# Sigmoid attention in plain float32 on half-array tiles, query chunk outermost, with the mixture woven into it

## The chip, the core and the metric

The kernel runs on one core of a Trainium2 chip. Its engines run side by side, each in its own program order, and meet at semaphores: TensorE (PE in the profile, with its weight loads as PEld), VectorE (DVE), ScalarE (ACT), GpSimd (POOL) and SyncE (SP), which issues most transfers. The metric is the device time of one execution in microseconds, as the median of three runs.

## What is computed

Five layers over 2 sequences. Image tokens (1024) pass a retention layer, text tokens (128) a small polynomial embedding; joined they are 1152 tokens of width 64 a sequence. Then come a masked softmax attention, a routed feed-forward with per-group weights, a sigmoid attention with 8 heads, and a mixture of 8 experts of which each token takes two. The change lies in the last two, and these are cut from the reference, simplified:

```python
# sigmoid attention, x: layer norm of h, (2, 1152, 64), 8 heads, F = 64
q, k, v = (heads(x @ W) for W in (Wq, Wk, Wv))
p = sigmoid(einsum('bhqd,bhkd->bhqk', q, k) * F ** 0.5)
h = h + relu(merge(p @ v) @ Wo)
# mixture, x: layer norm of h
w = top2(softmax(x @ router.T))          # renormed over the two
h = h + x + sum(w[e] * (gelu(x @ w1[e] + b1[e]) @ w2[e] + b2[e]) for e in range(8))
```

The scale is that of the kernels. No maximum and no sum is needed over a row of weights, so the heads' outputs add up freely. Query and key weights are merged ahead into one 64x64 matrix a head, and value and output weights into another.

## The kernel before

All is written out by hand in one block an engine (`@block.tensor`, `@block.vector` and so on), so each engine's order is the order of its code, and every dependence is a counting semaphore. Tensors on the chip are views of a few big ones (`halves`, `big`, `mid`, `raw1`, `raw2`, `tmp`, and `ps`, the eight PSUM banks).

- **Stages.** a (retention, to about 51 us), c (softmax attention, to 141), d (routed feed-forward, to 190), e (sigmoid attention, to 553.6), f (mixture, to the end).
- **Two halves of a number.** From stage c on, an operand is split into a rounded part (type fp32r) and its rest. `x_hl` holds both for the normed tokens, one above the other on 128 partitions. `product` (L383, L384) multiplies it with the rounded part and with the rest of the other operand, `product_w` (L390, L391) does it with a split weight as the stationary operand. The split of the merged weights is POOL's work (L312, L314, and copies at L322); DVE splits the normed tokens (L417 scaling, L421 cast, L424 subtraction).
- **Stage e.** A step is one block of 128 keys against one chunk of CH = 384 queries, for the two heads of a pair. `scores` (L383, L384) fills two banks, ACT's `pair_weights` (L1400) makes the sigmoid of both heads in one operation of 768 columns and writes to a ring of 6, and `pv` (L812) multiplies the values with it in plain f32: 64 value columns a head, so the two heads lie in the two column halves of the array. Order of the loops: head pair, sequence, key block, query chunk. Three banks collect the three chunks, DVE adds them to `acc` (L1168) once a pair and sequence. PE takes two steps at a time: `scores` of n + 2 and n + 3, then `pv` of n and n + 1. Of 216 steps, 162 run in a hardware loop over three pairs, the last 54 are written out.
- **Units.** The left side of the scores for a head and a chunk, `unit` (L390, L391), goes between the steps, one every four; DVE splits it (L1148, L1150). 48 in all, 6 of them ahead of the first step.
- **Lead-in of e.** Transposes of the normed tokens (L463), 18 value products of 512 columns, whose results ACT (L1385) and DVE (L1160) copy, and the first units.
- **Stage f.** `output` (L789) brings the sum of the heads back to token rows, `add_tiles` (L1186) adds it to h, a layer norm follows (L402 to L424, with POOL's power -0.5 at L305), then transposes, `router`, 22 small DVE operations for the two best experts (`gates`, L1229 to L1252) with the exponentials on ACT (L1392), `first_layer` (L390, L391) with gelu on ACT (L1417), the weights of the experts transposed (L869) and spread over partitions (L878), `weigh` on DVE (L1261), `second_layer` (L890, L892), a copy on ACT (L1431), `result` (L904) and `finish` (L1268). The first outputs, transposes and the router's first part are placed in the last 27 steps of stage e; the rest follows it. Two transfers write h.
- **POOL early.** `add_shared` (L334) adds the shared weights to the routed ones in 8 operations of 2048 columns, the first five once the first 40 groups are loaded, the others once the last 24 are.

## Time and profile before

| | us |
|---|---|
| median of three runs | 601.02 (599.93 to 603.77) |
| span of the profiled execution | 599.1 |
| PE busy | 544.8 |
| PE weight loads busy | 359.8 |
| ACT busy | 256.6 |
| DVE busy | 234.6 |
| POOL busy | 83.7 |

The profile comes from one execution. A matmul of plain f32 appears in it as two records of MATMUL (and two of LDWEIGHTS), one of fp32r as one. A record's length holds its way through the array, so records in a row overlap: what one costs is the distance of the starts. "x8" merges eight records of one line. A bracket gives the idle time ahead and who ended it.

### The profile page before, as it was taken

How to read it: one execution, taken by the hardware profiler on the slowest of the kernel's cores; microseconds unless marked ns; L12 is line 12 of the kernel's file. 1: busy time of each engine (PE TensorE's matmuls, PEld its weight loads, DVE VectorE, ACT ScalarE, POOL GpSimd, SP SyncE). 2: the span in 40 equal slices, each digit the busy share in tenths (PEclk: the TensorE clock that was granted, in tenths of full speed). 3: DMA queues.
4: the chain of work that ended last, by engine and by line, in shares of the span. 5: the costliest groups of instructions: out<-in, count | busy, mean ns of one | idle time of the engine just before them, and what ended most of it. 6: DMA issues, size and time to landing. Idle time of an engine off the chain costs nothing.

```text
span 599.1 us, 8272 instructions
## 1 busy us (share of the span) xinstructions
PE 544.8 (91%) x2960; PEld 359.8 (60%) x2960; DVE 234.6 (39%) x440; ACT 256.6 (43%) x396; POOL 83.7 (14%) x54
## 2 busy tenths in 40 slices
PE   5998196976999999999999999999999999998796
PEld 4645184543988666656666666665665666665563
DVE  7775737584637621212112211211222121335743
ACT  4001332433224654444545445544444544456760
POOL 1000897044202200100000000000000000020100
PEclk9999575996999999999999999999999999999999
DMA  8933331000000000000000000000000000000001
GB/s 323 278 108 102 101 96 54 1 1 1 1 1 19 0 2 1 0 1 1 0 0 0 0 0 0 0 0 0 0 0 1 2 0 1 1 0 1 1 2 39
DMA packets 14409, 17.03 MB, mean 28 GB/s; under 512 B 3936, under 2 KB 12400, under 8 KB 14320
## 3 DMA queue, kind: packets, MB, share of 16 engines
q1 hardware_dynamic: 14320, 16.69, 9.2%
q8 instruction: 16, 0.26, 0.2%
q14 instruction: 9, 0.07, 0.0%
q0 software_dynamic: 64, 0.00, 0.0%
HBM read 16.10 MB, written 0.59 MB: 28 GB/s over the span
## 4 chain that ended last, share of the span: by engine, by line
PE 81%; DVE 11%; ACT 3%; issue 2%; DMA 1%; POOL 1%; SPq 0%; DVEq 0%; ACTq 0%; POOLq 0%
PE ps L812 25%; PE ps L383 17%; PE ps L384 14%; PE ps L390 4%; PE ps L700 3%; PE ps L544 2%; PE ps L391 2%; DVE mid L1081 2%; PE ps L622 2%; PE ps L463 2%; PE ps L890 1%; DVE halves L424 1%; DVE small L1093 1%; PE ps L655 1%; DMA plain<-w_plain 1%
## 5 line engine op out<-in xcount | busy, mean ns | idle before, releaser
L1400 ACT ACTIVATE big<-ps 128x768 f32<-128x768 f32 x216 | 163.7, 809 | 173.2 <-PE ps L384 172.9
L383 PE MATMUL ps<-halves 128*128 128x384 f32 (+1 forms) x464 | 164.9, 355 | 2.4 <-ACT big L1400 1.6
L812 PE MATMUL ps<-big 128*64 128x384 f32 x864 | 163.0, 499 | 0.0
L384 PE MATMUL ps<-halves 128*128 128x384 f32 (+1 forms) x464 | 157.6, 340 | 0.0
L383 PEld LDWEIGHTS ps<-halves 128*128 128x128 f32 x464 | 87.2, 188 | 43.2 <-ACT big L1400 33.6
L1148 DVE CAST halves<-ps 128x384 fp32r<-128x384 f32 x48 | 26.7, 557 | 197.8 <-PE ps L391 194.4
L812 PEld LDWEIGHTS ps<-big 128*64 128x64 f32 x864 | 52.5, 136 | 65.7 <-issue 48.2
L384 PEld LDWEIGHTS ps<-halves 128*128 128x128 f32 x464 | 87.3, 188 | 1.3
L390 PE MATMUL ps<-halves,w_hi 128*128 128x384 f32 (+1 forms) x92 | 40.6, 441 | 11.5 <-DVE halves L953 5.4
L390 PEld LDWEIGHTS ps<-halves,w_hi 128*128 128x128 f32 x92 | 18.6, 202 | 42.9 <-issue 36.5
L305 POOL TENSOR_TENSOR stat<-stat 128x9 f32<-128x9 f32 (+2 forms) x11 | 15.6, 1420 | 155.1 <-DVE stat L414 155.1
L334 POOL TENSOR_TENSOR big<-big,plain 128x2048 f32<-128x2048 f32 x8 | 36.5, 4604 | 0.4 <-DMA big<-w_route 0.3
L391 PE MATMUL ps<-halves,w_lo 128*128 128x384 f32 (+1 forms) x92 | 33.9, 368 | 0.0
L1168 DVE TENSOR_TENSOR big<-ps,big 128x384 f32<-128x384 f32 x24 | 13.4, 557 | 48.8 <-PE ps L812 48.2
L463 PE MATMUL ps<-plain,halves 128*128 128x128 f32 x72 | 13.5, 335 | 20.4 <-DVE halves L424 19.9
L1356 ACT ACTIVATE mid<-ps,small 128x1152 f32<-128x1152 f32 (+7 forms) x18 | 16.0, 889 | 36.8 <-DVE small L1093 36.8
L318 POOL COPY big<-mid 128x1152 f32 (+1 forms) x8 | 9.2, 1150 | 157.6 <-PE ps L812 145.5
L700 PE MATMUL ps<-mid,big 128*128 128x108 f32 x256 | 29.3, 275 | 0.4 <-ACT mid L1366 0.4
L700 PEld LDWEIGHTS ps<-mid,big 128*128 128x128 f32 x256 | 29.0, 192 | 0.6 <-issue 0.6
L622 PE MATMUL ps<-mid 128*64 128x512 f32 (+3 forms) x72 | 19.3, 605 | 9.2 <-DVE mid L1081 8.2
L1150 DVE TENSOR_TENSOR halves<-ps,halves 128x384 fp32r<-128x384 f32 x48 | 26.8, 557 | 1.7
L463 PEld LDWEIGHTS ps<-plain,halves 128*128 128x128 f32 x72 | 10.3, 171 | 25.7 <-issue 22.6
(179 smaller groups left out, 520.8 us busy)
## 6 DMA issues: line engine op xcount, KB each, us to landing
big<-w_route SPq DMA_DIRECT2D x64, 128.0 KB, 2.1
mid<-gamma_t SPq DMA_DIRECT2D x8, 512.0 KB, 8.4
raw<-x_stack SPq DMA_DIRECT2D x4, 256.0 KB, 3.4
big<-w_factors SPq DMA_DIRECT2D x1, 960.0 KB, 17.6
out<-raw SPq DMA_DIRECT2D x2, 288.0 KB, 2.7
plain<-w_plain SPq DMA_DIRECT2D x1, 489.5 KB, 5.7
raw<-w_stack SPq DMA_DIRECT2D x1, 388.0 KB, 12.7
big<-w_late SPq DMA_DIRECT2D x1, 256.0 KB, 3.7
```

The costliest lines, as they stand in the source:

```text
L334: pool.tensor_tensor(w, w, plain[:, K_WS:K_WS + WG].unsqueeze(1).broadcast_to([P, DG, WG]), ALU.add)\
L383: pe.matmul(dst, stationary, moving_hi, start=True, stop=False)
L384: m = pe.matmul(dst, stationary, moving_lo, start=False, stop=True)
L390: pe.matmul(dst, w_pair[0], moving, start=True, stop=False)
L391: m = pe.matmul(dst, w_pair[1], moving, start=False, stop=True)
L463: m = pe.transpose(bank(tr_bank(st, n), i * P, (i + 1) * P), split[:, t0 + i, :].bitcast(F32), ident)
L622: m = pe.matmul(ps[r * D:(r + 1) * D, 6 * BANK:6 * BANK + k * P], vs[n % 3], pc_tiles[n % 3][:, r, 0:k, :], start=(j == 0), stop=(j == J - ...
L700: m = pe.matmul(bank(n % 4, g * GT, (g + 3) * GT).rearrange("p (r t) -> p r t", r=3), wr[:, c * DG + g, l, :], hid[l][:, o + g * GT:o + (g ...
L812: m = pe.matmul(ps[hd * D:(hd + 1) * D, c * BANK:c * BANK + CH], v_cur[b][:, j, hd * D:(hd + 1) * D], pe_ring[:, n % RING, hd, :], start=( ...
L1148: dve.tensor_copy(hi, src).then_inc(s("e_hi"), 1)
L1150: dve.tensor_tensor(g_lo[b][:, hd, cols], src, hi.bitcast(F32), ALU.subtract).then_inc(s("e_proj_read"), 1)
L1400: act.activation(pe_ring[:, n % RING, :, :], ps[:, o:o + 2 * BANK].rearrange("p (h t) -> p h t", h=2)[:, :, 0:CH], ACT.Sigmoid, scale=floa ...
```

## The change

- **Plain f32.** The splits of stages e and f go: POOL's split of the merged weights with its copies, DVE's casts and subtractions, the lower halves of `x_hl`. The norms of e and f write their result twice side by side (`x2` in `xs`), so that the transpose `x_t` holds the same 64 rows in both partition halves. The router and expert weights come in by a transfer of their own.
- **Scores** of a step are two matmuls with 64 rows each (L762): head 0 in the upper row half of the array, head 1 in the lower, each to its own bank. Values (L780) stay two matmuls in the column halves. Units, value products and both expert layers use quarters, 64 rows by 64 columns.
- **Query chunk outermost.** Steps run over sequence, chunk, head pair, key block. A chunk's 36 steps (WIN) over all four pairs collect in one bank, so `acc` is written once a chunk. There are 24 units, each for both heads of a pair and a chunk.
- **Tanh.** sigmoid(s) = (1 + tanh(s/2))/2. The ring holds tanh, `chunk_output` adds the sum of all values (`v_sum`, made from the summed tokens), and `half_id2` halves at the transposition. Ring of 4; the weights of step n wait for `pv` of n - 4.
- **Mixture woven in.** While PE works on chunk k it does the mixture of chunk k - 1 at fixed steps i of the window (`mixture`). Only the last chunk's stands behind the attention, in series. In the first window nine value products, the transposes and the value sum of the second sequence take that place (`late_values`).
- **Exponentials on POOL** as e to a power (24 columns a chunk), so that ACT needs no other table than that of gelu and tanh. In the lead-in it shares the nine value copies with DVE. h is written in six transfers.
- All steps are written out; there is no hardware loop in stage e.

```diff
+        UNITS = K * PAIRS
+        STEPS = UNITS * J
+        WIN = PAIRS * J
...
+        UNIT_AT = (3, 12, 21, 31)
+        V_AT = (5, 7, 9, 14, 16, 18, 23, 25, 27)
...
-            pool.tensor_copy(w_hi[:, W_EM:NWM], raw1[:, 0:NWM - W_EM]).then_inc(s("merged_hi"), 1)
-            pool.wait_ge(s("merged_hi"), 1)
-            pool.tensor_tensor(w_lo[:, W_EM:NWM], raw1[:, 0:NWM - W_EM], w_hi[:, W_EM:NWM].bitcast(F32),
-                               ALU.subtract).then_inc(s("merged_lo"), 1)
...
+                pool.wait_ge(s("f_logits"), f + 1)
+                pool.tensor_tensor(gate[1][:, t, :], base_e.unsqueeze(2).broadcast_to([P, KT, ME]), gate[0][:, t, :],
+                                   ALU.pow).then_inc(s("f_exp"), 1)
...
+            def unit(u, banks):
+                b, c, pair = unit_of(u)
+                for r in range(2):
+                    x = x_t[r * D:(r + 1) * D, b * S + c * CH + r * HALF:b * S + c * CH + (r + 1) * HALF]
+                    for hd in range(2):
+                        w = wm[r * D:(r + 1) * D, (2 * pair + hd) * D:(2 * pair + hd + 1) * D]
+                        m = pe.matmul(ps[hd * D:(hd + 1) * D, banks[r] * BANK:banks[r] * BANK + HALF], w, x, start=True, stop=True)
+                m.then_inc(s("e_unit"), 1)
...
-            def scores(step, last=False):
-                b, (j, c) = step // STEPS, order(step, last)
...
-                    product(pe, bank(3 + 2 * (step % 2) + hd, 0, CH), x_hl[:, (b * J + j) * P:(b * J + j + 1) * P],
-                            g_hi[b][:, hd, c * CH:(c + 1) * CH], g_lo[b][:, hd, c * CH:(c + 1) * CH],
-                            s("e_qk") if hd == 1 else None)
...
+                    o = (2 + 2 * (n % 2) + hd) * BANK
+                    x = x_t[hd * D:(hd + 1) * D, (b * J + j) * P:(b * J + j + 1) * P]
+                    m = pe.matmul(ps[:, o:o + CH], x, g_ring[u % GR][hd * D:(hd + 1) * D, :], start=True, stop=True)
+                m.then_inc(s("e_qk"), 1)
...
+                o = acc_banks(n // WIN)[0] * BANK
+                for hd in range(2):
+                    v = v_all[:, t, (2 * pair + hd) * D:(2 * pair + hd + 1) * D]
+                    m = pe.matmul(ps[hd * D:(hd + 1) * D, o:o + CH], v, pe_ring[:, n % RING, hd, :],
+                                  start=first, stop=last, skip_group_check=True)
+                m.then_inc(s("e_pv"), 1)
...
+            def first_layer(f, half, banks):
+                for r in range(2):
+                    u = 2 * half + r
+                    for k in range(2):
+                        w = w_f[r * D:(r + 1) * D, L_F1 + u * P + k * D:L_F1 + u * P + (k + 1) * D]
+                        m = pe.matmul(ps[k * D:(k + 1) * D, banks[r] * BANK:banks[r] * BANK + CH], w, xf[f % 2][r * D:(r + 1) * D, :],
+                                      start=True, stop=True)
+                m.then_inc(s("f_1"), 1)
...
+            def mixture(f, i):
+                X, Y = side_banks(f + 1)
+                if i == 2:
+                    output(f, X)
+                if i == 9:
+                    chunk_transposes(f, Y)
+                if i == 10:
+                    router(f, X)
+                if i == 14:
+                    pe.wait_ge(s("e_g"), (f + 1) * PAIRS + 3)
+                    first_layer(f, 0, (X, Y))
+                if i == 17:
+                    pe.wait_ge(s("f_z"), 4 * f + 2)
+                    first_layer(f, 1, (X, Y))
+                if i == 23:
+                    pe.wait_ge(s("e_g"), (f + 1) * PAIRS + 4)
+                    combine_transposes(f, X)
+                if i in (24, 25, 26, 27):
+                    u = i - 24
+                    if u == 1:
+                        pe.wait_ge(s("f_ct"), f + 1)
+                    if u >= 2:
+                        pe.wait_ge(s("f_hc"), 4 * f + u - 1)
+                    spread(f, u, (Y, X)[u % 2])
+                if i == 29:
+                    second_layer(f, (X, Y))
+                if i == 33:
+                    pe.wait_ge(s("e_g"), min((f + 1) * PAIRS + 5, UNITS))
+                    result(f, X)
...
+                elif i == UNIT_AT[0]:
+                    pe.wait_ge(s("h4"), f + 1)
+                elif i == UNIT_AT[1]:
+                    pe.wait_ge(s("f_logits"), f + 1)
+                elif i == UNIT_AT[2]:
+                    pe.wait_ge(s("f_z"), 4 * (f + 1))
+                else:
+                    pe.wait_ge(s("f_yt"), f + 1)
...
+            for n in range(STEPS):
+                k, i = n // WIN, n % WIN
+                if n % 2 == 0:
+                    if n + 2 < STEPS:
+                        scores(n + 2)
+                        scores(n + 3)
+                    pv(n)
+                    pv(n + 1)
+                if k == 0:
+                    late_values(i)
+                else:
+                    mixture(k - 1, i)
+                u = k * PAIRS + UNIT_AT.index(i) + 1 if i in UNIT_AT else UNITS
+                if u < UNITS:
+                    before_unit(k, i)
+                    unit(u, side_banks(k))
...
+            for f in range(K - 1):
+                X, Y = side_banks(f + 1)
+                u = (f + 1) * PAIRS
+                chunk_output(f)
+                add_tiles(f, X)
+                copy_unit(u + 1)
+                norm_first(dve, "f", f)
+                norm_second(dve, "f", f)
+                copy_chunk(f, Y)
+                gates_start(f, X)
+                copy_unit(u + 2)
+                gates(f)
+                copy_unit(u + 3)
+                copy_combine(f, X)
+                for n in range(ME // 2):
+                    weigh(f, n, (Y, X)[n % 2])
+                fold(f, X)
+                if u + 4 < UNITS:
+                    copy_unit(u + 4)
+                finish(f, X)
...
+                o = (2 + 2 * (n % 2)) * BANK
+                act.wait_ge(s("e_qk"), n + 1)
+                if n >= RING:
+                    act.wait_ge(s("e_pv"), n - RING + 1)
+                act.activation(pe_ring[:, n % RING, :, :],
+                               ps[:, o:o + 2 * BANK].rearrange("p (h t) -> p h t", h=2)[:, :, 0:CH],
+                               ACT.Tanh, scale=0.5 * float(D) ** 0.5).then_inc(s("e_sig"), 1)
...
+                if i in (16, 17, 19, 20):
+                    u = (16, 17, 19, 20).index(i)
+                    hidden(f, u, (X, Y)[u % 2])
+                if i == 31:
+                    second_bank(f, Y)
```

PE in the middle of stage e before: one step's scores for two heads (four fp32r products), two steps of values (L812), a unit, and the next scores.

```order
L383 MATMUL ps<-halves 128x384
L384 MATMUL ps<-halves 128x384
L383 MATMUL ps<-halves 128x384
L384 MATMUL ps<-halves 128x384
L812 MATMUL ps<-big 64x384 x4
L834 REGISTER_ALU
L390 MATMUL ps<-halves,w_hi 128x384
L391 MATMUL ps<-halves,w_lo 128x384
```

PE in the second window after: a unit (L726, quarters), two steps of scores (L762, row halves), two steps of values (L780, column halves), and half of the first expert layer of the chunk before (L813, quarters).

```order
L726 MATMUL ps<-x_t,raw 64x192 x4
L762 MATMUL ps<-big,x_t 128x384 x4
L780 MATMUL ps<-big,mid 64x384 x4
L813 MATMUL ps<-big 64x384 x4
L762 MATMUL ps<-big,x_t 128x384 x4
L780 MATMUL ps<-big,mid 64x384 x4
L813 MATMUL ps<-big 64x384 x4
L762 MATMUL ps<-big,x_t 128x384 x4
L780 MATMUL ps<-big,mid 64x384 x4
```

Four score products a step became two, the unit is four short ones, and the expert layer, which stood behind the attention, stands between values and scores.

PE's last rows before: spreads (L878), second layers (L890, L892) and results (L904) of the last chunks; those of all six lie behind the attention.

```order
L890 MATMUL ps<-mid,raw 64x384 x4
L892 MATMUL ps<-halves,w_b 128x384
L878 MATMUL ps<-halves 128x384 x2
L904 MATMUL ps<-plain,big 128x64 x3
L878 MATMUL ps<-halves 128x384 x2
L890 MATMUL ps<-mid,raw 64x384 x4
L892 MATMUL ps<-halves,w_b 128x384
L878 MATMUL ps<-halves 128x384 x2
L904 MATMUL ps<-plain,big 128x64 x3
L890 MATMUL ps<-mid,raw 64x384 x4
L892 MATMUL ps<-halves,w_b 128x384
L904 MATMUL ps<-plain,big 128x64 x3
```

PE's last rows after: the last values (L780), then the outputs, transposes, router, both layers and result of one chunk.

```order
L780 MATMUL ps<-big,mid 64x384 x4
L788 MATMUL ps<-plain,big 128x64 x3
L795 MATMUL ps<-plain,xs 128x128 x3
L803 MATMUL ps<-big 128x8 x3
L813 MATMUL ps<-big 64x384 x8
L821 MATMUL ps<-plain,halves 16x128 x3
L829 MATMUL ps<-halves 128x384 x4
L837 MATMUL ps<-big,raw 64x384 x8
L846 MATMUL ps<-plain,big 128x64 x3
L849 MATMUL ps<-big,halves 128x64 x3
```

The work of five chunks has left the end, and what stays is one chain.

ACT before, across the end of the attention: weights of the scores, the exponentials (L1392) and gelus (L1417), each with a table load.

```order
L1400 ACTIVATE big<-ps 128x768 x2
L1392 ACT_TABLE_LOAD
L1392 ACTIVATE big<-big 128x96
L1400 ACT_TABLE_LOAD
L1400 ACTIVATE big<-ps 128x768 x3
L1417 ACT_TABLE_LOAD
L1417 ACTIVATE mid<-ps,plain 128x384 x2
```

ACT in the second and third window after: tanh (L1446), gelu (L1454) and a copy (L1458).

```order
L1446 ACTIVATE big<-ps 128x768 [waits e_pv,e_qk] x49
L1454 ACTIVATE big<-ps,plain 128x384 [waits f_1]
L1446 ACTIVATE big<-ps 128x768 [waits e_pv,e_qk]
L1454 ACTIVATE big<-ps,plain 128x384 [waits f_1]
L1446 ACTIVATE big<-ps 128x768 [waits e_pv,e_qk] x2
L1454 ACTIVATE big<-ps,plain 128x384 [waits f_1]
L1446 ACTIVATE big<-ps 128x768 [waits e_pv,e_qk]
L1454 ACTIVATE big<-ps,plain 128x384 [waits f_1]
L1446 ACTIVATE big<-ps 128x768 [waits e_pv,e_qk] x11
```

The table loads are gone and gelus stand between weights: an order that ACT keeps even where the gelu has to wait (`f_1`).

## Rows read from the trace of the kernel before

**Rows 1.** Busy time of the engines, from the page's first part.

```profile
PE 544.8 (91%) x2960; PEld 359.8 (60%) x2960; DVE 234.6 (39%) x440; ACT 256.6 (43%) x396; POOL 83.7 (14%) x54
```

**Rows 2.** Windows: stretch, length, busy us of PE, PEld, DVE, ACT, POOL; clock, DMA.

```profile
187.00:207.00 20.00, 17.72 (x90) 13.55 (x89) 16.20 (x34) 14.01 (x25) 3.68 (x4) 1.00 0.04 14
207.00:553.60 346.60, 345.02 (x1852) 215.17 (x1850) 76.89 (x157) 169.97 (x224) 19.46 (x20) 1.00 0.00 0
553.60:599.10 45.50, 35.94 (x200) 23.96 (x198) 24.27 (x68) 21.69 (x41) 2.05 (x3) 0.98 0.06 14
```

**Rows 3.** Timeline, one pair of steps: start, length, engine, line, operation [idle before].

```profile
302.37 1.51 ACT L1400 ACTIVATE big<-ps 128x768 f32<-128x768 f32 x2 [1.87 <-PE ps L384]
...
302.96 1.51 PE L812 MATMUL ps<-big 128*64 128x384 f32 x8
...
304.40 0.44 PE L383 MATMUL ps<-halves 128*128 128x384 f32 x1
304.69 0.34 PE L384 MATMUL ps<-halves 128*128 128x384 f32 x1
...
305.73 0.34 PE L384 MATMUL ps<-halves 128*128 128x384 f32 x1
306.00 1.19 PE L812 MATMUL ps<-big 128*64 128x384 f32 x6
```

**Rows 4.** Timeline of the last value products and what follows them.

```profile
550.92 2.80 PE L812 MATMUL ps<-big 128*64 128x384 f32 x16
...
553.65 0.45 PE L390 MATMUL ps<-halves,w_hi 128*128 128x384 f32 x1
```

**Rows 5.** Timeline of an output part between values and scores.

```profile
528.45 0.88 PE L789 MATMUL ps<-plain,big 128*128 128x64 f32 x6
...
529.14 0.42 PE L383 MATMUL ps<-halves 128*128 128x384 f32 x1
529.37 0.36 DVE L1186 SCALAR_TENSOR_TENSOR raw<-ps,raw 128x192 f32<-128x192 f32 x1 [1.92 <-PE ps L789]
```

**Rows 6.** Timeline of the tail: a norm, the second gates, the last add.

```profile
556.86 0.35 DVE L402 TENSOR_REDUCE stat<-raw 128x3 f32<-128x192 f32 x1
...
558.67 0.86 POOL L305 TENSOR_TENSOR stat<-stat 128x3 f32<-128x3 f32 x1 [2.97 <-DVE stat L414]
...
564.43 0.20 DVE L1229 TENSOR_REDUCE big<-big 128x6 f32<-128x48 f32 x1 [0.31 <-ACT big L1392]
...
569.36 0.21 DVE L1252 TENSOR_TENSOR halves<-big,halves 128x48 fp32r<-128x48 f32 x1
...
594.80 0.76 DVE L1268 TENSOR_TENSOR raw<-ps,raw 128x576 f32<-128x576 f32 x1 [3.45 <-PE ps L904]
```

**Rows 7.** Groups by line and shape: busy us, mean ns, idle before.

```profile
L305 POOL TENSOR_TENSOR stat<-stat 128x9 f32<-128x9 f32 x6 | 10.8, 1810 | 129.1 <-DVE stat L414 129.1
...
L305 POOL TENSOR_TENSOR stat<-stat 128x3 f32<-128x3 f32 x4 | 3.4, 860 | 19.2 <-DVE stat L414 19.2
```

**Rows 8.** Timeline of POOL and DVE in the early stage.

```profile
67.48 3.82 POOL L314 TENSOR_TENSOR w_lo<-raw,w_hi 128x1536 fp32r<-128x1536 f32 x1
...
67.94 4.84 DVE L424 TENSOR_TENSOR halves<-tmp,halves 128x576 fp32r<-128x576 f32 x2
...
73.95 22.52 POOL L334 TENSOR_TENSOR big<-big,plain 128x2048 f32<-128x2048 f32 x5
...
92.63 3.89 DVE L1081 TENSOR_SCALAR mid<-mid,small 128x64 f32<-128x64 f32 x1
...
97.22 4.15 DVE L1081 TENSOR_SCALAR mid<-mid,small 128x64 f32<-128x64 f32 x1
...
102.21 0.25 DVE L1081 TENSOR_SCALAR mid<-mid,small 128x64 f32<-128x64 f32 x1
```

**Rows 9.** Timeline of the lead-in: stage d's last add, the first values.

```profile
190.31 0.36 DVE L1120 TENSOR_TENSOR raw<-ps,raw 128x192 f32<-128x192 f32 x1
...
207.11 0.54 PE L812 MATMUL ps<-big 128*64 128x384 f32 x2
```

More of the change, by code:

```diff
@@ L13 @@
+import math
 from contextlib import ExitStack
@@ L908, in mixture @@
-            def mixture(steps):
-                for n in steps:
-                    if n < len(FU):
-                        spread(n)
-                    if n >= 4 and n % 4 == 1:
-                        second_layer(n // 4 - 1)
-                    if n >= 4 and n % 4 == 3:
-                        result(n // 4 - 1)
-            first_layer(range(2))
-            pe.wait_ge(s("f_split"), 3)
-            transpose_group(pe, "f", 4)
-            output(4)
-            first_layer(range(2, 4))
@@ new lines, in _ @@
+            pe.wait_ge(s("e_xn"), 1)
+            pe.wait_ge(s("h3"), 3)
+            for g in range(3):
+                transpose_group(pe, "e", g)
+            pe.wait_ge(s("merged"), 2)
+            pe.wait_ge(s("e_xt"), 3)
+            unit(0, (6, 7))
+            for t in range(J):
+                if t >= 3:
+                    values_read(t - 3)
+                values(t, V_PAIR[t % 3])
+            values_read(7)
+            scores(0)
+            values_read(8)
+            scores(1)
@@ L1305, in _ @@
+            f = K - 1
+            chunk_output(f)
+            add_tiles(f, 2)
+            norm_first(dve, "f", f)
+            norm_second(dve, "f", f)
+            copy_chunk(f, 3)
+            gates_start(f, 4)
+            gates(f)
+            copy_combine(f, 3)
+            for n in range(ME // 2):
+                weigh(f, n, (4, 0, 5, 2)[n])
+            fold(f, 6)
+            finish(f, 1)
         @block.scalar
```

724 lines of the change are left out of this document (310 added, 414 removed).

## Prediction

> **What bounds the kernel now.** I read the page's busy times first: PE is busy 544.8 of 599.1 us [rows 1]. The stage windows then show where: from 207.0 to 553.6 PE is busy 345.0 of 346.6 us with the clock at its upper level (granted 1.00, 2.4 GHz), and in the last 45.5 us it is busy 35.9 us [rows 2]. So a microsecond of PE work in the attention costs a microsecond, and only the last stage and the short lead-in from 187 to 207 have holes to win. The timeline of one pair of steps gives the cost inside [rows 3]. Eight value records start at 302.96, the scores at 304.40 and the next values at 306.00: a pair of steps takes 3.04 us, 1.44 for values and 1.60 for scores, while ACT waited 1.87 us before its two weights. Within the scores, the six starts from 304.69 to 305.73 are 0.174 us apart, and 0.29 lies between the first and the second.
>
> Units for the sum, from rows. Sixteen value records take 553.65 - 550.92 = 2.73 us, eight take 1.44, so eight more cost 1.29: two records of 384 columns, one for each head, pass in 0.32 us [rows 3, 4]. What is left of 1.44 is 0.15: 0.05 for the first load of 64 columns and 0.10 to empty the array. The first score start pays 0.11 for a load of 128 columns. So a change of shape costs 0.15 us ahead of 64-column weights and 0.21 ahead of 128-column ones. Short f32 records with 128-column weights cost (529.14 - 528.45)/6 = 0.115 us each [rows 5].
>
> **Scores.** Before, a step has four fp32r records of 0.174 us one behind the other. After, it has two plain matmuls, which I take as two records each like those of the values, one row half of the array for each head. No row shows two row halves at work. The nearest is the column pair of [rows 4]; as it, a pair of steps is 0.21 + 4 x 0.322 = 1.50 for scores and 1.44 for values: 2.94. The upper bound is the same records one behind the other, 4 x 0.322 more (4.23). Below, nothing is faster than 0.32 for two records, unless the 0.36 us of changes go. I take 2.94, as the hardware work has the form of the column pair. 108 pairs: 108 x 0.10 = **10.6 us saved**. ACT's tanh has sigmoid's shape and I price it the same; two weights take 1.51 of 2.94 us, so it stays hidden.
>
> **Rest of the attention before.** From the first pair block (207.11 - 1.60 = 205.5) to 553.65 are 348.1 us [rows 4, 9]. 108 pairs less the last scores are 326.5; the other 21.6 us are 42 units of two fp32r records (0.35 each by [rows 3]), outputs, transposes and one router part.
>
> **Rest of the attention after**, all on PE between pairs:
> - 23 units: 0.15 + two slots of 192 columns, 0.32, = 0.47; 11 us.
> - First window: nine value products of 256 columns (0.58 each), nine transposes, eight tiny sum products, one wait for DVE's copy of the transposes: 8.4.
> - The mixture of five chunks, which stood in the tail. Per chunk: outputs 0.88 (six short records and a change), transposes 0.43, router 0.75, first layer 2 x 0.80, combine transposes 0.43, spreads 1.10 (four of 0.174 and two changes), second layer 1.44, result 1.65 (twelve short records in two shapes); 8.3, times 5 = 41.4.
> - Waits. The unit at step 3 stands right behind the outputs and waits for add_tiles: 0.26 us until DVE begins and 0.36 for it [rows 5], about 0.65 with the way back. The scores behind the first layer's first half wait for a weight that ACT has queued behind a gelu which itself waits for that half; gelu and weight in a row come to 2.4 us where PE has 1.4: about 1.0. Together 1.65 x 5 = 8.2. Behind these waits stand the next pair and so everything.
>
> Sum 69.0. The attention then takes 108 x 2.94 - 1.50 + 69.0 = 385.0 us, **36.9 more than before**.
>
> **Lead-in.** PE now waits for the third h3 before any transpose: DVE's last add ends 190.31 + 0.36 = 190.7 [rows 9]. Nine transposes (1.0), the copies (to 192.9), unit 0, DVE's copy of it and its sum over 1152 columns (1.9), four DVE copies of values of 0.7 (to 198.3; DVE takes 0.36 us for 192 columns and 0.76 for 576 [rows 5, 6], so about 0.56 for 384 and 0.7 for 512), two score steps and the value sum put the first pair block at 201.0 instead of 205.5: **4.5 saved**. Splits and half the values are off this path.
>
> **Early stage.** POOL's split of the merged weights (3.82 us its longest part) and two small copies go. DVE's two subtractions beside it took 4.84 us for what alone is about 1.4, and a 64-column scaling took 3.89 and 4.15 us while POOL's add_shared ran, against 0.25 without [rows 8]. POOL's five adds (22.52 us) now start near 66.9 instead of 73.95, hit the subtractions instead (about 3.7 us later for the second batch, of which 1.9 reaches PE), are done by 89.4 and free the scalings at 92.63 and 97.22; the sixth add still waits for its DMA at 96.8 and catches a later one (2.5). Net 1.9 - 4.1 - 3.9 + 2.5 = **3.6 saved**, with bounds of 0 and 11.9.
>
> **Tail.** Before: 599.1 - 553.65 = 45.5. After, one chunk alone in series, from the last value: chunk_output with its latency 0.8, outputs 1.1, add_tiles 0.5, the norm as from 556.86 to POOL's end at 559.53 2.7 [rows 6], scaling 0.6, transposes 0.5, copy 0.8, router 0.9, two DVE steps 0.6. Then the exponentials on POOL: its pow takes 0.86 us for 3 elements a partition and 1.81 for 9 [rows 7], 0.158 an element, so 24 take about 4.2. Gates 5.0 (22 operations; 564.43 to 569.57 before), combine and its copy 1.3, spread and four weighs 2.7, second layer 1.5, two copies 1.3, result 1.7, finish 0.6, output 3.5 as after 595.56 [rows 6]. That is 30.3, and 31.0 with some matmuls at the lower clock: **14.5 saved**.
>
> **Sum.** 599.1 + 36.9 - 4.5 - 3.6 - 14.5 = 613.4 us of span. The median before stands 1.9 above the span, so 615.3; I predict **615 us**. In words: PE is full in both, the plain scores cost it almost what the split ones did, and filling the holes of the tail is paid with 41 us in a stage that has none.
>
> A rule that speaks against the change: the Trainium skill (TensorEngine Tiling (Array Packing), Key Properties) says that a change of tiling mode drains the engine. The trace agrees for the change between column halves and the full array: 0.27 us lie between the last score start and the first value start where 0.16 is streaming [rows 3]. Without that rule the eight insertions of a chunk would be cheaper by 0.1 each, 4 us in all.
>
> **Rivals.**
> 1. The row halves overlap less well than the column halves. If only the first weight load of the second half is in series, 0.11 a pair, 627. If every load of a slot is, 0.43 a pair: 661. For it: weights have 128 columns per head here and 64 in the values. Against it: single score records hide a 128-column load within 0.174 us. Chances 0.10 and 0.04. The Trainium skill (TensorE: Matmul & The Clock Gate, Measured speedup vs the span model) gives 3.07 times for four row tiles; an estimate at that 77% makes four slots 1.67 us and the kernel some 656. The column pair here shows no such loss.
> 2. The change doesn't do what it says: row halves don't overlap at all. 108 x 1.29 more: 754. No row speaks for it but that none shows it. 0.05.
> 3. The early stage and the waits come out well: POOL and DVE never meet (11.9 instead of 3.6) and the two waits per chunk vanish in slack: 615 - 8.3 - 8.2 = 599, or 607 with one of them. This is within 1% of before. 0.14 together.
> 4. The other side, faster: changes between the two half-array shapes cost nothing, because the next group's loads and first columns run while the last ones leave. A pair is 2.94 - 0.36 = 2.58, 39 us less: 576. It decides from 0.13 us a pair on (601), and from 0.19 on the kernel is more than 1% faster. Against it: the 0.10 us is paid in both directions between values and scores in every pair [rows 3]. 0.05.
>
> **Numbers.** Forecast (606 to 624): 0.62. Range for 8 in 10: 602 to 630, which takes in the first form of rival 1 and half of rival 3. It leaves out 576 to 601, 661 and 754. About 1% (6 us) is what a measurement of this kernel can tell from no change. Faster: 0.05 (rival 4). Within 1%: 0.14. Slower: 0.81.
>
> **What would show it.** After: the start of one value group to the next without an insertion 2.94 us (3.04 before, 3.05 or 3.37 under rival 1, 4.2 under rival 2); two score records of the two heads starting within 0.02 us; first values near 199; attention 385 us and PE still busy over 95% of it; a stall of 0.6 us in front of a unit at step 3 and of 1.0 in front of scores behind the first layer, once in a window; six POOL pows of 24 columns of 4.2 us; a tail of 31 us. It is wrong if the mixture's pieces cost PE much less than 8.3 us a chunk, or if the score pairs differ from 1.50.

## The result and the profile after

| | before | after |
|---|---|---|
| median, us | 602.39 (four runs, 599.93 to 605.61) | 620.15 (four runs, 616.52 to 622.85) |
| span of the profiled execution | 599.1 | 614.6 |
| first value to end of last value | 346.6 | 380.0 |
| tail, from the last value's end | 45.4 | 31.7 |

The ratio is 1.0275, with a 95% interval of 1.0198 to 1.0352: slower, as the interval excludes no change; it leaves open whether it is 2% or more. The quotient of the two medians alone is 1.0295. The forecast was 615, slower; the median lies 5 us above it and inside the range. The attention grew by 33.4 us, the tail gave 13.7 back, and in this pair of profiles the first value product starts 4.2 us earlier, at 202.91 instead of 207.11.

The page after, its busy time and the two matmul groups of a step. The columns of a group are line, engine, operation, shapes, count, then busy us, mean ns, and the idle time ahead.

```profile
PE 551.2 (90%) x3340; PEld 284.2 (46%) x3340; DVE 211.1 (34%) x480; ACT 233.6 (38%) x358; POOL 88.7 (14%) x45
...
L762 PE MATMUL ps<-big,x_t 64*128 64x384 f32 x864 | 170.9, 510 | 3.0 <-ACT big L1446 2.8
L780 PE MATMUL ps<-big,mid 128*64 128x384 f32 x864 | 163.2, 499 | 0.0
```

The windows of the stages after (stretch, length, busy us of PE, PEld, DVE, ACT, POOL; clock; DMA):

```profile
201.40:582.90 381.50, 376.08 (x2335) 159.51 (x2332) 80.84 (x241) 174.53 (x240) 28.01 (x15) 1.00 0.01 2
582.90:614.60 31.70, 14.27 (x66) 8.26 (x66) 11.39 (x40) 2.58 (x5) 5.60 (x3) 0.55 0.02 5
```

They answer to [rows 2]. PE is nearly as full in the attention as it was (98.6% against 99.5%), and the attention is longer. DVE and ACT are far from full there, POOL too. In the tail PE is busy less than half of the time; its mean granted clock there is 0.55, as it stands at the lower level, 1.2 GHz, from 586.2 us on, where the kernel before held the upper level until 597.7.

The timeline of PE in the second window, with both halves of the first expert layer (L813), answers to [rows 3]:

```profile
285.80 1.51 PE L780 MATMUL ps<-big,mid 128*64 128x384 f32 x8
287.24 0.56 PE L726 MATMUL ps<-x_t,raw 64*64 64x192 f32 x8
287.73 1.56 PE L762 MATMUL ps<-big,x_t 64*128 64x384 f32 x8
289.22 1.51 PE L780 MATMUL ps<-big,mid 128*64 128x384 f32 x8
290.66 0.88 PE L813 MATMUL ps<-big 64*64 64x384 f32 x8
291.46 0.92 PE L762 MATMUL ps<-big,x_t 64*128 64x384 f32 x4
292.94 0.92 PE L762 MATMUL ps<-big,x_t 64*128 64x384 f32 x4 [0.56 <-ACT big L1446]
293.78 1.51 PE L780 MATMUL ps<-big,mid 128*64 128x384 f32 x8
295.22 0.88 PE L813 MATMUL ps<-big 64*64 64x384 f32 x8
```

Read by starts, scores take 289.22 - 287.73 = 1.49 us, values 290.66 - 289.22 = 1.44: a pair of 2.93 (2.94 foretold, 3.04 before). A unit costs 0.49, half an expert layer 0.80. From 291.46 to 293.78 the scores take 2.32, that is 0.83 more: the second step's scores wait for a weight that ACT has queued behind a gelu. The other stall stands at the unit behind the outputs:

```profile
269.62 0.88 PE L788 MATMUL ps<-plain,big 128*128 128x64 f32 x6
270.96 0.56 PE L726 MATMUL ps<-x_t,raw 64*64 64x192 f32 x8 [0.45 <-DVE raw L1220]
```

1.34 us pass from start to start. Without the wait it is 0.81 (measured in e6 below), so 0.53 are stall.

### The profile page after: what moved, and what is told of

It reads as the page before. It is cut to its first block, busy times and chain, and to the rows that moved or that the text cites. A ratio compares the mean times of both kernels' runs of the same rounds, so it can differ in the third digit from the quotient of the medians.

```text
span 614.6 us, 8535 instructions
## 1 busy us (share of the span) xinstructions
PE 551.2 (90%) x3340; PEld 284.2 (46%) x3340; DVE 211.1 (34%) x480; ACT 233.6 (38%) x358; POOL 88.7 (14%) x45
## 4 chain that ended last, share of the span: by engine, by line
PE 81%; DVE 10%; issue 3%; ACT 2%; POOL 1%; DMA 1%; POOLq 1%; SPq 0%; ACTq 0%; DVEq 0%
PE ps L762 26%; PE ps L780 25%; PE ps L533 2%; PE ps L688 2%; PE ps L366 2%; PE ps L610 2%; PE ps L367 2%; PE ps L726 2%; PE ps L735 2%; PE ps L837 2%; PE ps L813 1%; PE ps L451 1%; DVE halves L411 1%; POOL stat L316 1%; PE ps L829 1%
## 5 line engine op out<-in xcount | busy, mean ns | idle before, releaser
L1446 ACT ACTIVATE big<-ps 128x768 f32<-128x768 f32 x216 | 164.4, 809 | 176.1 <-PE ps L762 176.1
L762 PE MATMUL ps<-big,x_t 64*128 64x384 f32 x864 | 170.9, 510 | 3.0 <-ACT big L1446 2.8
L780 PE MATMUL ps<-big,mid 128*64 128x384 f32 x864 | 163.2, 499 | 0.0
L762 PEld LDWEIGHTS ps<-big,x_t 64*128 64x128 f32 x864 | 76.0, 186 | 72.4 <-issue 27.0
L780 PEld LDWEIGHTS ps<-big,mid 128*64 128x64 f32 x864 | 52.4, 136 | 97.0 <-issue 77.8
L316 POOL TENSOR_TENSOR stat<-stat 128x3 f32<-128x3 f32 (+2 forms) x13 | 16.3, 1255 | 444.2 <-DVE stat L397 444.2
L1186 DVE COPY big<-ps 128x384 f32<-128x384 f32 x24 | 13.4, 557 | 85.2 <-PE ps L726 85.2
L360 POOL TENSOR_TENSOR big<-small,big 128x24 f32<-128x24 f32 x6 | 25.0, 4164 | 47.7 <-DVE big L1245 47.7
L1454 ACT ACTIVATE big<-ps,plain 128x384 f32<-128x384 f32 x24 | 13.7, 579 | 31.3 <-PE ps L813 31.3
L1130 DVE TENSOR_REDUCE small<-ps 128x1 f32<-128x1152 f32 (+7 forms) x18 | 16.8, 938 | 14.0 <-PE ps L649 13.9
L373 PE MATMUL ps<-halves,w_hi 128*128 128x384 f32 (+1 forms) x20 | 9.9, 493 | 8.9 <-DVE halves L990 5.1
L643 PE MATMUL ps<-halves 128*128 128x512 f32 (+3 forms) x34 | 14.7, 431 | 2.8 <-ACT mid L1408 2.2
L726 PE MATMUL ps<-x_t,raw 64*64 64x192 f32 x192 | 13.7, 356 | 3.4 <-DVE raw L1220 2.3
```

The source lines that it names most:

```text
L316: pool.tensor_tensor(stat[:, 2, t], stat[:, 1, t], stat[:, 3, t], ALU.pow).then_inc(s(st + "_rstd"), 1)
L360: pool.tensor_tensor(gate[1][:, t, :], base_e.unsqueeze(2).broadcast_to([P, KT, ME]), gate[0][:, t, :], ALU.pow).then_inc(s("f_exp"), 1)
L643: pe.matmul(ps[:, o + c0:o + c1], x_hl[:, (b * J + j) * P:(b * J + j + 1) * P], gc_hi[b][:, c0:c1], start=True, stop=False, skip_group_che ...
L726: m = pe.matmul(ps[hd * D:(hd + 1) * D, banks[r] * BANK:banks[r] * BANK + HALF], w, x, start=True, stop=True)
L762: m = pe.matmul(ps[:, o:o + CH], x, g_ring[u % GR][hd * D:(hd + 1) * D, :], start=True, stop=True)
L780: m = pe.matmul(ps[hd * D:(hd + 1) * D, o:o + CH], v, pe_ring[:, n % RING, hd, :], start=first, stop=last, skip_group_check=True)
```

## Experiments

All are variants of the changed kernel, but for the last two. The spread of the early part between executions (last experiment) is larger than some of the effects, so where only one profile was taken I compare the length from the first value product to the end of the last, and the tail. For the changed kernel these are 380.0 and 31.7 us.

### Do the row halves pass side by side?

```diff
-                    x = x_t[hd * D:(hd + 1) * D, ...]
-                    m = pe.matmul(ps[:, o:o + CH], x, g_ring[u % GR][hd * D:(hd + 1) * D, :], ...)
+                    x = x_t[0:D, ...]
+                    m = pe.matmul(ps[:, o:o + CH], x, g_ring[u % GR][0:D, :], ...)
```

> Change: the scores of head 1 are taken from the upper row half as well (rows 0 to 63 of x_t and of the unit), so both heads' products want the same rows of the array; head 1's scores are those of head 0, which is another computation. Number and size of all instructions stay. Theory (two row halves pass side by side, and that is what makes plain float32 scores as cheap as the split ones): the four slots of 0.322 us a pair of steps come one behind the other, 108 x 1.29 = 139 us more, a span near 754 and a score group of 2.78 us in place of 1.49. Rival (something else sets the pace of the score records, such as loads or issue, and the row halves do not matter): within 5 us of the changed kernel's 616.

The span was 754.2 us, the time 756.1. The timeline:

```profile
284.30 1.51 PE L780 MATMUL ps<-big,mid 128*64 128x384 f32 x8
285.74 2.84 PE L762 MATMUL ps<-big,x_t 64*128 64x384 f32 x8
288.51 1.51 PE L780 MATMUL ps<-big,mid 128*64 128x384 f32 x8
```

The same eight records take 2.77 us instead of 1.49. So two row halves pass in the time of one, which the column pair of [rows 4] had only made likely. The kernel's output is wrong in this run, as head 1 gets head 0's scores; number and size of the products stay.

### What does a change of shape cost?

First, twice as many changes:

```diff
-                if n % 2 == 0:
-                    if n + 2 < STEPS:
-                        scores(n + 2)
-                        scores(n + 3)
-                    pv(n)
-                    pv(n + 1)
+                if n + 2 < STEPS:
+                    scores(n + 2)
+                pv(n)
```

> Change: PE takes one step at a time, scores of n + 2 then values of n, so that row halves and column halves alternate twice as often; all else stays. Theory (a change of shape costs 0.15 us ahead of the values and 0.21 ahead of the scores, whatever lies around it): 108 x 0.36 = 39 us more, a span near 653. Rival 4 of the prediction in a weaker form (what is paid is a wait on the semaphore of ACT or a fixed start, and changes of shape cost nothing or little): 615 to 620. A rise well above 39 would say that ACT's weights come on the path, which I do not expect: each still has 1.4 us or more of slack.

The span was 648.1, the time 649.99; from first value to last it is 413.0, 33.0 more. The timeline:

```profile
302.90 0.87 PE L780 MATMUL ps<-big,mid 128*64 128x384 f32 x4
303.70 0.92 PE L762 MATMUL ps<-big,x_t 64*128 64x384 f32 x4
304.55 0.87 PE L780 MATMUL ps<-big,mid 128*64 128x384 f32 x4
305.34 0.88 PE L813 MATMUL ps<-big 64*64 64x384 f32 x8
306.15 0.92 PE L762 MATMUL ps<-big,x_t 64*128 64x384 f32 x4
```

A step costs 0.80 + 0.85; averaged over the undisturbed groups of the run it is 0.796 + 0.846 = 1.64, so two cost 3.28 instead of 2.93: 108 x 0.35 = 38 us more for the changes, and 2 more as the spreads (L829 in the changed kernel) now stand one by one. That only 33 arrive has its reason in the last two rows: the scores behind the expert layer don't wait any more, and nor does the unit, and the two stalls of a window (5 x 1.36 = 6.8 us) are gone.

Then the other way, the same work in other shapes. Scores in quarters:

```diff
-                    m = pe.matmul(ps[:, o:o + CH], x, g_ring[...], ...)
+                    for k in range(2):
+                        x = x_t[hd * D:(hd + 1) * D, (b * J + j) * P + k * D:(b * J + j) * P + (k + 1) * D]
+                        m = pe.matmul(ps[k * D:(k + 1) * D, o:o + CH], x, g_ring[...], ...)
```

> Change: each score product of 64 rows by 128 columns becomes two of 64 by 64 (quarters of the array), same results in the same banks; twice the records in the scores. Theory A (a change costs 0.05 for a load of 64 columns or 0.11 for one of 128, and 0.10 to empty the array): the score group goes from 1.49 to 1.43 us, 108 x 0.06 = 6.5 us less, 608 to 610. Rival B (the cost does not depend on the width of the load): the same time, 616. Rival C (twice the records do not pass four abreast, as only the expert layer's eight records show): a slot costs more than 0.32 us and the time rises by over 10 us.

The median was 610.22, with a ratio to the kernel before of 1.014 (1.0078 to 1.0202); first value to last 369.3, 10.7 less. Theory A has the sign but not the working. The timeline, a unit with the pair behind it and then an undisturbed pair:

```profile
300.53 0.56 PE L726 MATMUL ps<-x_t,raw 64*64 64x192 f32 x8
300.90 1.47 PE L763 MATMUL ps<-big,x_t 64*64 64x384 f32 x16
302.30 1.51 PE L781 MATMUL ps<-big,mid 128*64 128x384 f32 x8
...
307.61 1.52 PE L763 MATMUL ps<-big,x_t 64*64 64x384 f32 x16
309.06 1.19 PE L781 MATMUL ps<-big,mid 128*64 128x384 f32 x6
```

An undisturbed pair went from 2.93 to 2.89 only (309.06 - 307.61 = 1.45 for its scores), 4 us in all; the rest came where quarters now stand beside quarters, a unit (0.38 instead of 0.49) or an expert layer, with the next scores (302.30 - 300.90 = 1.40 instead of 1.49). So it is not the width of the load that matters most, but the shape of the neighbour.

Scores and values in quarters, with a bank for each half of the keys:

```diff
+                for r in range(2):
+                    o = acc_banks(n // WIN)[r] * BANK
+                    for hd in range(2):
+                        v = v_all[r * D:(r + 1) * D, t, (2 * pair + hd) * D:(2 * pair + hd + 1) * D]
+                        m = pe.matmul(ps[hd * D:(hd + 1) * D, o:o + CH], v, pe_ring[r * D:(r + 1) * D, n % RING, hd, :], ...)
...
+                dve.tensor_tensor(acc[f % 2], bank(o[1], 0, CH), acc[f % 2], ALU.add).then_inc(s("e_acc"), 1)
```

> Change: scores as in e3, and values in quarters too: each of the two row halves (64 keys) of a value product adds up in a bank of its own, and DVE adds the two banks once a chunk (one more operation of 384 columns in each chunk). Scores and values then have one shape, and no change of shape is left between them. Theory (the change of shape is what costs 0.15 + 0.21 us a pair): a pair of steps takes 8 x 0.322 = 2.58 us in place of 2.93, 108 x 0.35 = 38 us less, about 5 us given back where DVE's second operation stands in front of the outputs and the unit at step 3; 580 to 586, below the kernel before the change. Rival D (the price is paid at each group's start whatever its shape, for a load that cannot be hidden or for the semaphore): 616 to 622, the pair at 2.93. Rival C: records of quarters cost more, and the time rises above 620.

The median was 585.08 and the ratio 0.9725 (0.9667 to 0.9783): the attention from first value to last is 342.1, 37.9 less. The timeline:

```profile
289.84 1.47 PE L763 MATMUL ps<-big,x_t 64*64 64x384 f32 x16
291.13 1.47 PE L782 MATMUL ps<-big,mid 64*64 64x384 f32 x16
292.42 0.51 PE L726 MATMUL ps<-x_t,raw 64*64 64x192 f32 x8
292.74 1.47 PE L763 MATMUL ps<-big,x_t 64*64 64x384 f32 x16
```

A group starts every 1.29 us, which is sixteen records without any gap; the pair is 2.58, and twice the number of records costs nothing. So the 0.35 us of a pair beyond streaming were the changes: rival D would have left the pair at 2.93. The stall at the unit did not grow, and so the 5 us that I had set aside for DVE's second operation were not needed in the attention. In the tail it does show: from the last value's end to the outputs 1.33 us pass instead of 0.72.

The fourth combination, scores in row halves and values in quarters:

> Change: values in quarters as in e4, scores in row halves of 64x128 as in the changed kernel; the missing one of the four combinations. Measured so far for a pair of steps: row halves and column halves 2.93 us, quarters and column halves 2.84, quarters alone 2.58. Theory (what costs is that the next group has another shape, whichever two they are): 1.29 + 1.29 of streaming, 0.20 ahead of the scores with their load of 128 columns and 0.11 ahead of the quarters, a pair of 2.89 and an attention near 342 + 108 x 0.31 = 375.5 us from first value to last. Rival (the column halves of the values, with 128 rows to a tile, are what costs on both sides): 2.58 to 2.64, an attention of 342 to 349.

First value to last took 374.3, the span was 610.2:

```profile
274.42 1.56 PE L762 MATMUL ps<-big,x_t 64*128 64x384 f32 x8
275.91 1.52 PE L781 MATMUL ps<-big,mid 64*64 64x384 f32 x16
277.36 1.56 PE L762 MATMUL ps<-big,x_t 64*128 64x384 f32 x8
```

The pair is 277.36 - 274.42 = 2.94. The rival falls. My 2.89 was 0.05 low, since it was built on a pair of 2.84 that I had read in the scores' run at a place behind a unit, where it was undisturbed on one side only. The total came out near my 375.5 by luck, because units and expert layers are again cheaper beside quarters. So the four pairs are 2.93, 2.89, 2.94 and, with one shape, 2.58: each of the three pairings of unlike shapes that were run costs 0.31 to 0.36 us a pair.

### Does the woven mixture cost its full length?

```diff
             def first_layer(f, half, banks):
+                if f < K - 1:
+                    pe.sem_inc(s("f_1"), 1)
+                    return
```

and likewise in the other seven functions of the mixture.

> Change: PE's products of the mixture of the first five chunks (outputs, transposes, router, both layers, spreads, result) are left out; PE only raises their semaphores, so that the waits of the other engines and of PE stay in place and DVE, ACT and POOL do all their work on whatever lies in the banks. The output of those chunks is wrong for that reason. Theory (the attention has no holes, so the woven products cost their full length): the attention was 381.3 us; with 7.7 us of products and at least part of 1.3 us of waits less per chunk it is 333 to 343, a span of 566 to 577. Rival (the woven work fills waits for ACT's weights or for semaphores that would stand there anyway): less than 10 us of change, a span over 604.

The window of the attention in this run, to be held against the first one of after:

```profile
203.90:536.30 332.40, 331.99 (x1995) 133.62 (x1993) 79.13 (x239) 172.51 (x239) 28.02 (x15) 1.00 0.01 2
```

380.0 - 332.4 = 47.6 us, 9.5 for each woven chunk, and the span was 567.9. That is the sum of the pieces and the two stalls: outputs 0.81, transposes 0.48, router 0.69, first layer 1.62, combine transposes 0.43, spreads 1.09, second layer 1.45, result 1.62 make 8.2, and 1.36 of stall 9.55. Nothing of the woven work was hidden. Without it the changed attention would be 14.2 us shorter than the one before (332.4 against 346.6). What the weaving alone gave back in the tail was not measured: no kernel was run with the other edits and without it.

### Can the two stalls be had?

```diff
-                if i == 2:
+                if i == 0:
                     output(f, X)
...
-                if i in (16, 17, 19, 20):
-                    u = (16, 17, 19, 20).index(i)
-                    hidden(f, u, (X, Y)[u % 2])
+                for u in {17: (0, 1), 19: (2, 3)}.get(i, ()):
+                    hidden(f, u, (X, Y)[u % 2])
```

> Change: the outputs of a chunk go in at step 0 of the window in place of step 2, one pair of steps ahead of the unit at step 3, and ACT takes the gelus of the first layer two by two behind the weights of steps 17 and 19 in place of one each behind 16, 17, 19 and 20. The same work, other places. Theory (the two stalls of a window, 0.5 us in front of the unit and 0.83 in front of the scores, lie on the path): 5 x 1.33 = 6.7 us less, a span of about 608 at the same early stage, an attention of 374.7 in place of 381.3. Rival (the wait moves on to the next weight or unit, since ACT or DVE have no more slack there): attention above 379.

The median was 612.01, the ratio 1.0149 (1.009 to 1.0209), first value to last 373.2: 6.8 less, all of it. The scores behind the expert layer are one unbroken group of 1.49:

```profile
291.81 0.88 PE L813 MATMUL ps<-big 64*64 64x384 f32 x8
292.61 1.56 PE L762 MATMUL ps<-big,x_t 64*128 64x384 f32 x8
294.10 1.51 PE L780 MATMUL ps<-big,mid 128*64 128x384 f32 x8
```

### The exponentials at the end

```diff
+            act.activation(small[:, 8:9], stat[:, 3, 0:1], ACT.Exp).then_inc(s("f_table"), 1)
+            act.wait_ge(s("f_logits"), f + 1)
+            act.activation(gate[1][:, t, :], gate[0][:, t, :], ACT.Exp).then_inc(s("f_exp"), 1)
```

> Change: only the last chunk's exponentials (24 columns) go back from POOL's power to ACT's Exp; a dummy Exp behind the last weights loads its table while DVE works on the norm. Theory (POOL's 4.16 us stand alone on the chain of the tail): Exp takes about 0.2 us, the tail goes from 31.9 to about 28.0, 3.9 us less; the other five chunks gain nothing. Rival (the load of gelu's table that follows delays the gelus past the gates, which only need DVE): the gain is under 2 us.

Two rows of the changed kernel, then four of this run:

```profile
591.75 4.16 POOL L360 TENSOR_TENSOR big<-small,big 128x24 f32<-128x24 f32 x1 [2.90 <-DVE big L1245]
...
595.94 0.18 DVE L1260 TENSOR_REDUCE big<-big 128x3 f32<-128x24 f32 x1 [4.28 <-POOL big L360]
```

```profile
597.58 0.22 ACT L1478 ACTIVATE big<-big 128x24 f32<-128x24 f32 x1 [10.88 <-DVE big L1247]
597.82 1.28 ACT L1456 ACT_TABLE_LOAD   x1
...
599.12 1.99 ACT L1456 ACTIVATE big<-ps,plain 128x384 f32<-128x384 f32 x4
...
602.56 0.81 PE L823 MATMUL ps<-plain,halves 128*16 128x128 f32 x3 [2.69 <-DVE halves L1283]
```

The tail is 27.8 us, 4.0 less. The load of gelu's table is there, 1.28 us, but the gelus end at 601.1, before the transposes of the experts' weights (L823) begin at 602.56. The median of 616.97 (ratio 1.0224, 1.0161 to 1.0287) shows little more than the direction: this profile's first value came at 208.8, 5.9 us later than in the other.

### All of it together

> Change: e4_all_quarters with both edits of e6 and e7. Theory (the three add up): e4's profile had a pair of 2.58 us and, per window, 0.5 us of stall in front of the unit and 1.0 in front of the scores; 5 x 1.5 = 7.5 and 3.9 less than its 579.6 of span: 568, a median near 573. Rival (at 2.58 us a pair two weights and two gelus of ACT, 2.8 us, no longer fit into one pair, so the stall only moves): 571 to 574 of span, a stall of 0.3 or more left behind the first layer.

The median of six runs was 570.43; without the longest, 576.0, it is 569.31, and the ratio to the kernel before is 0.9428 (0.9376 to 0.9481), the best of both kernels and all variants. The rival falls: no scores behind the first layer wait in this profile.

```profile
286.25 1.47 PE L765 MATMUL ps<-big,x_t 64*64 64x384 f32 x16
287.54 1.47 PE L784 MATMUL ps<-big,mid 64*64 64x384 f32 x16
288.83 0.82 PE L817 MATMUL ps<-big 64*64 64x384 f32 x8
289.48 1.47 PE L765 MATMUL ps<-big,x_t 64*64 64x384 f32 x16
```

No gap is left between these groups; the attention takes 334.6 us, 7.5 less than e4's, and the tail 28.4, 4.0 less. The span of 571.9 rather than 568 goes back to the early part, whose first value was at 208.9 here and at 205.2 in e4. The changes towards the products on the full array stay: values ahead of a spread (L829 in the changed kernel) still take 1.40 us and not 1.29.

### The early part, with no edit

> No edit: the kernel before, profiled again, because the early stages of the nine profiles of the changed kernel and its variants differ by up to 6 us with one and the same code (first values between 202.9 and 208.9 us), and the only profile of the kernel before had TensorE at its upper clock for the whole of the first 50 us. Theory (the early part scatters, and the one profile of before shows its good end): stage a ends later than in that profile, where the first sum of the norm was at 58.3 us, somewhere between 59 and 63; the attention and the tail stay at 348.1 and 45.5 us to within 0.5. Rival (the changed kernel's code slows its own early part): within 0.5 us of 58.3 again.

> No edit: the kernel before once more, for the scatter. Theory: as for b1_same, a stage a that ends between 59 and 63 us. Rival: within 0.5 us of 58.3.

The times were 604.64 and 608.26, the spans 602.6 and 606.4. The first sum of the norm and the window from 20 to 30 us, of the first:

```profile
61.90 0.76 DVE L402 TENSOR_REDUCE stat<-raw 128x9 f32<-128x576 f32 x1
```

```profile
20.00:30.00 10.00, 10.00 (x34) 5.74 (x35) 6.30 (x6) 0.00 (x0) 0.00 (x0) 0.77 0.96 235
```

and of the second:

```profile
62.98 0.76 DVE L402 TENSOR_REDUCE stat<-raw 128x9 f32<-128x576 f32 x1
```

In the profile that the prediction was made from it was at 58.34, and the window reads:

```profile
20.00:30.00 10.00, 10.00 (x43) 5.47 (x41) 8.14 (x20) 0.00 (x0) 0.00 (x0) 1.00 0.98 236
```

There the clock is at 2.4 GHz throughout and 43 records pass; in the first of the new profiles it is so for part of the window (mean 0.77) and 34 pass. In the changed kernel it was at 62.91. The attention took 346.6 in all three profiles of the kernel before; the tail took 45.4, 45.4 and 46.2, so that of the second new profile misses my 0.5. Stage a scatters by 4.6 us with the same code before the change, and over the changed kernel and its variants by 5.9 (57.0 to 62.9), and the profile against which the prediction was made was the best of three. Over all 13 profiles this goes with the clock: the three in which it never fell to 1.2 GHz in the first 57 us (the prediction's, e5, e9) have the first norm sum at 57.0 to 58.6, the ten others at 59.1 to 63.0. What decides whether the clock stays at 2.4 GHz there, with PE busy 9.4 to 10 of the 10 us of that window, stays open. Over ten profiles of the changed kernel and its variants the first value lay between 202.9 and 208.9, on average at 205.2; over three of the kernel before at 210.4.

## Why the prediction held, and where it was off

- **What bounds, and the score pair: right.** PE stays the bound (98.6% busy in the attention), row halves pass side by side (the two heads' first records start 0.007 us apart, at 199.369 and 199.376), the pair is 2.93 against 2.94. Taking the price of two row halves from a pair of column halves was a guess with a 19% doubt on it, and e1 shows that the doubt, 139 us, was real. The 10.6 us were booked on 108 pairs at 3.04; in the trace of before, the 42 pairs behind a unit take 2.92. The attention before was measured as a whole (348.1), so its sum does not suffer, only the split between pairs and units.
- **The price of a change: right.** 0.15 and 0.21 were worked out from one pair of steps [rows 3]; e4 removes both and gets 0.35 a pair. How each splits into a load and the emptying of the array is less sure: a load of 64 columns in place of 128 gained 0.04 us ahead of the scores in e3, where the split says 0.06. The Trainium skill says, on the page TensorEngine Tiling (Array Packing) in Key Properties, that a change of the tiling mode drains the engine; e2, e3, e4 and e9 agree, with 0.31 to 0.36 us for two changes. The loss that I weighed from the Trainium skill's page TensorE: Matmul & The Clock Gate (Measured speedup vs the span model, 3.07 for four row tiles) doesn't appear here with tiles of 64 rows: two row halves passed eight records in 1.49 us against 2.77 in series, and quarters sixteen in 1.29 without a gap.
- **The weaving: right, 1% too dear.** Pieces 8.2 us a chunk against 8.3, and e5 shows all of it on the path. This is the term that makes the kernel slower: 41 us of work and 6.8 of waits into a stage without holes, for a tail that is 13.7 shorter by all edits together.
- **Waits: right places, a bit too long.** 0.53 and 0.83 us instead of 0.65 and 1.0, so 6.8 instead of 8.2; e6 takes both away and gets 6.8.
- **The attention's total:** 381.4 us from the first pair block against 385.0. Besides the waits (1.4), 1 us is the pair and 0.8 the first window (7.6 against 8.4).
- **Lead-in: off by 1.4.** From the end of the last h3 add to the first value 16.4 us before, 13.4 after: 3.1 saved and not 4.5. My chain from that add to the first pair block came out at 10.3 us and took 11.9. A row of after shows what I had not priced, the clock; before, it was granted in full from 187 to 207 [rows 2].

```profile
187.00:201.40 14.40, 10.74 (x113) 6.86 (x113) 8.48 (x17) 6.82 (x12) 2.17 (x2) 0.76 0.12 40
```

  PE stood idle for 2.98 us before the transposes, and from 190.3 to 197.1 us the granted clock was at its lower level, 1.2 GHz. For that time the value products and not their copies set the pace: ACT waited 1.1 us and DVE up to 1.0 for them between copies, which I had put one behind the other. All ten profiles of the changed kernel and its variants have this idle time and 6.8 or 10.2 us at the lower level here; no run takes it away.
- **Early stage: the term that failed.** I had 3.6 saved. The mechanism is there, as the rows of after that answer to [rows 8] show:

```profile
71.51 5.98 DVE L411 TENSOR_TENSOR halves<-tmp,halves 128x576 fp32r<-128x576 f32 x2
...
94.17 1.28 DVE L1118 TENSOR_SCALAR mid<-mid,small 128x64 f32<-128x64 f32 x1
...
100.20 0.89 DVE L1118 TENSOR_SCALAR mid<-mid,small 128x64 f32<-128x64 f32 x1
```

  The two scalings of 3.9 and 4.2 us became 1.3 and 0.9, the subtractions went from 4.84 to 5.98. From the first norm sum to the last h3 add this profile took 126.6 us against 132.3, 5.7 less. But the norm itself began 4.6 later, behind a slower stage a, so the last add came only 1.1 earlier. And the gain scatters: over the ten profiles this stretch is 126.6 to 133.7, on average 130.9, against 132.3, 132.3 and 134.1 before. On average 2.0 are saved. The step took a meeting of two engines read from one execution as a fixed price (in e6 the longer of these scalings took 4.2 us again). Much of the scatter goes with the clock: the three shortest stretches (126.6 to 128.5) spend 41 to 42 us at 1.2 GHz, the two next (129.8, 131.0) 48 to 49, the five longest (132.8 to 133.7) 55 to 59. No run separates cause and effect there.
- **Tail: the total nearly right, in part by luck.** 31.7 against 31.0; POOL's power took 4.16 as foretold from an element's 0.158, and e7 shows that it stood on the path. But I had 0.7 us for the lower clock, and PE's pieces cost far more. The last second layer, sixteen records, took 2.9 us from its start to the copy's, where I had 1.5 and the attention's take 1.45:

```profile
604.97 2.84 PE L837 MATMUL ps<-big,raw 64*64 64x384 f32 x16 [1.15 <-DVE big L1292]
```

  With transposes, router and result the pieces took 8.4 us for 4.6 foretold. The last add and the output took 2.6 for 4.1, and small savings elsewhere gave back another 0.8. In e2 and e9 the clock is at its upper level in most of the last stretch, and from the result's start to the end of the kernel 4.3 us pass there, against 5.6 here.
- **Why 620 and not 615.** With averages for the early part, the changes sum to 33.4 - 5.2 - 13.7 = 14.5 us, where 14.3 was foretold: too much for the attention and too much saved at the start cancelled, which is luck. Of the base, 1.4 us are the median before, 602.39 now and 601.0 in my sum. 602.39 + 14.5 = 616.9, and the 3.2 us up to 620.15 have no trace: the four runs of the changed kernel lie between 616.5 and 622.9, and the profiled one is the shortest.
- **Rivals.** 1 and 2 fell with e1. 3 fell too: the waits did not vanish (6.8 of 8.2 us stood), though e6 removes them by moving the work, and 2.0 us on average were saved early and not 11.9. 4, the faster one, named the right place: it said that the 0.36 of changes would be free between two half-array shapes. They are not, but with one shape for both the changes are gone, and the kernel lies near its price (576 foretold, 585 and with the rest 570 measured).

## What to carry to other kernels

If an engine is full, count what its groups of instructions cost beyond streaming before anything is moved into it: here 0.35 us at each pair of groups, 38 us in all, lay in the change of tile shape, and giving both groups the same quarters gave back 37.9 of the 47.6 us that the weaving cost. Moving work out of a serial tail into a full stage pays only if the tail falls by more than the work is long; the tail fell by 14 us, the work was 41 and its waits 7. The lead-in behind an idle TensorE and the serial tail both ran largely at 1.2 GHz here, so their matmuls had to be priced with rows at that level. And before a few us of an early stage are put into a sum, look at whether they are the same in two executions.

## What was unexpected

- Halving the tile to 64x64 and doubling the records costs nothing: sixteen records of 384 columns pass in 1.29 us (0.081 each), eight of 64x128 in 1.28 beyond their change. The values even need a second bank and one more DVE operation a chunk, which shows only in the tail, with 0.6 us.
- The same code of stage a ended 4.6 us apart in three executions, with a mean granted clock of 1.00, 0.77 and 0.66 between 20 and 30 us. That is more than the 2.0 us that the change saved between that stage and the lead-in.
